# A 4-bit FFN's down projection as plain F32 products, with other engines for the roundings around it

## The diff under test

Chunks 2 and 3 are kept as signed products, no longer chunks 2, 3, 6 and 7. The down projection takes the rounded product and the weights as plain F32, one product in place of three terms; there is no low half of either, and GpSimd no longer splits the weights of it. In the product pass the gate roundings of the kept chunks move to GpSimd (two had been VectorE's, two ScalarE's), ScalarE takes all others, and it has eight buffers for roundings of up where it had four. In the last pass GpSimd rounds gate again for all 20 pieces, and up for the first six; ScalarE rounds up for the others and writes the F32 copy. VectorE makes the rounded products only. The scale of up is worked out a little earlier in the gate pass. Some buffers get other places.

```diff
         def kept(q):
 
-            return q // 2 in (1, 3)
+            return q // 2 == 1
...
+        def up_integers(q):
+
+            return (tui, tui_more)[q % 8 // 4][:, q % 4, :]
 
         def gate_rounded(engine, q):
-            vector = gate_by_vector(q)
-            engine.wait_ge(pi_vector if vector else pi_scalar,
-                           sum(gate_by_vector(i) == vector for i in range(q + 1)))
+            engine.wait_ge(pi_pool if kept(q) else pi_scalar, sum(kept(i) == kept(q) for i in range(q + 1)))
...
         def piece_kept(n):
-            return n % KI in (1, 3)
...
+            return n % KI == 1
+
+        made_again = [n for n in range(4 * KI) if not piece_kept(n)]
...
-            down_rows = wd[0][:, 0:2, :].rearrange("p j d -> p (j d)")
+            old_rows = xT[1][:, 0, 0:512]
...
             def down(tg, t, j):
-                for i, (a, w) in enumerate(TERMS):
-                    last = mm(bank[tg % 2 * 4 + t][:, 0:D], oI[a][:, tg % 2, j, t * P:(t + 1) * P],
-                              wd[w][:, j, :], start=(j == 0 and i == 0), stop=(j == KI - 1 and i == 2))
+                last = mm(bank[tg % 2 * 4 + t][:, 0:D], oI[:, tg % 2, j, t * P:(t + 1) * P], wd[:, j, :],
+                          start=j == 0, stop=j == KI - 1)
                 if j == KI - 1:
                     last.then_inc(down_done, 1)
...
-                    pe.wait_ge(ol_ready, tg * KI + j + 1)
+                    pe.wait_ge(of_ready, tg * KI + j + 1)
...
-            for q in range(4 * KI + 1):
+            for q in range(4 * KI):
...
+            def up_rounding(q):
+                nc.scalar.activation(up_integers(q), up_chunk(q), act_copy if kept(q) else ACT.Abs,
+                                     scale=small[:, 12:13]).then_inc(ui_ready, 1)
 
             act.wait_ge(scale_ready, 2)
-            for q in range(4):
-                nc.scalar.activation(tui[:, q, :], up_chunk(q), act_copy if kept(q) else ACT.Abs,
-                                     scale=small[:, 12:13]).then_inc(ui_ready, 1)
+            for q in range(2):
+                up_rounding(q)
+            sigmoid(4 * KI)
+            for q in range(2, 6):
+                up_rounding(q)
             act.wait_ge(scale_ready, 3)
             for q in range(NCH):
                 if q >= 4:
                     act.wait_ge(o_ready, q - 3)
-                if not gate_by_vector(q):
-                    nc.scalar.activation(tpi[:, q % 4, :], gate_c[:, q * CH:(q + 1) * CH],
-                                         act_copy if kept(q) else ACT.Abs,
-                                         scale=small[:, 21:22] if kept(q) else small[:, 16:17]).then_inc(pi_scalar, 1)
-                if q >= 4:
-                    nc.scalar.activation(tui[:, q % 4, :], up_chunk(q), act_copy if kept(q) else ACT.Abs,
-                                         scale=small[:, 12:13]).then_inc(ui_ready, 1)
-
+                if not kept(q):
+                    nc.scalar.activation(tpi[:, q % 4, :], gate_c[:, q * CH:(q + 1) * CH], ACT.Abs,
+                                         scale=small[:, 16:17]).then_inc(pi_scalar, 1)
+                if 2 <= q < NCH - 4:
+                    up_rounding(q + 4)
+
             for n in range(4 * KI):
-                if n + 3 < 4 * KI:
-                    prepare(n + 3)
-                rounded(act, n)
                 tg, j = n // KI, n % KI
+                act.wait_ge(oi_ready, n + 1)
                 if tg >= 2 and j == 0:
                     act.wait_ge(down_done, 4 * (tg - 1))
-                high(oI[0][:, tg % 2, j, :], oint(n)).then_inc(oh_ready, 1)
+                high(oI[:, tg % 2, j, :], oint(n)).then_inc(of_ready, 1)
+                k = remade(n) + GS
+                if not piece_kept(n) and k < len(made_again):
+                    nc.scalar.activation(tur[:, k % GS, :], up_piece(made_again[k]), act_copy,
+                                         scale=small[:, 12:13]).then_inc(tu_scalar, 1)
...
-                if q + ahead < 4 * KI:
+                if q + ahead < 4 * KI - 1:
                     up_maximum(q + ahead).then_inc(gu_max, 1)
-
-                if q == 4 * KI - ahead:
+                if q + ahead == 4 * KI - 2:
+                    up_maximum(4 * KI - 1).then_inc(gu_max, 1)
                     dve.wait_ge(gu_max, 4 * KI)
                     scale_column(amax[:, 1, 0:4 * KI])
-                if q == 4 * KI - ahead + 1:
+                if q + ahead == 4 * KI - 1:
                     scale_values(2, s1(7), 13, 12, s1(4))
...
-            def gate_rounding(q):
-                wait(dve, o_ready, q - 3)
-                V.tensor_scalar(tpi[:, q % 4, :], gate_c[:, q * CH:(q + 1) * CH], s1(21), None,
-                                ALU.mult).then_inc(pi_vector, 1)
-
-            gate_rounding(3)
             for q in range(NCH):
-                if q == 5:
-                    gate_rounding(7)
                 dve.wait_ge(ui_ready, q + 1)
                 wait(dve, o_ready, q - 1)
+                gate_rounded(dve, q)
                 if kept(q):
-                    gate_rounded(dve, q)
-                    V.tensor_tensor_reduce(unused[:, q % 2, :], tpi[:, q % 4, :], tui[:, q % 4, :], -1.0, 0.0,
+                    V.tensor_tensor_reduce(unused[:, q % 2, :], tpi[:, q % 4, :], up_integers(q), -1.0, 0.0,
                                            ALU.mult, ALU.max, negative(q))
-                    V.tensor_tensor_reduce(up_chunk(q), tpi[:, q % 4, :], tui[:, q % 4, :], 1.0, 0.0,
+                    V.tensor_tensor_reduce(up_chunk(q), tpi[:, q % 4, :], up_integers(q), 1.0, 0.0,
                                            ALU.mult, ALU.max, amax[:, 3, q:q + 1]).then_inc(o_ready, 1)
                 else:
-                    gate_rounded(dve, q)
-                    V.tensor_tensor_reduce(unused[:, q % 2, :], tpi[:, q % 4, :], tui[:, q % 4, :], 1.0, 0.0,
+                    V.tensor_tensor_reduce(unused[:, q % 2, :], tpi[:, q % 4, :], up_integers(q), 1.0, 0.0,
                                            ALU.mult, ALU.max, amax[:, 3, q:q + 1]).then_inc(o_ready, 1)
             dve.wait_ge(o_ready, NCH)
-            def gate_again(k):
-
-                if again_by_scalar(k):
-                    return
-                n = [i for i in range(4 * KI) if not piece_kept(i)][k]
-                remade_free(dve, k - GS)
-                V.tensor_scalar(tgi[:, k % GS, :], gate_piece(n), s1(21), None, ALU.mult).then_inc(ti_vector, 1)
-
             scale_column(amax[:, 3, 0:NCH + sum(map(kept, range(NCH)))])
-            for k in range(2):
-                gate_again(k)
             scale_values(4, s1(9), 18, 19, s1(17))
             V.tensor_scalar(s1(20), s1(18), gates[:, 1:2], None, ALU.mult).then_inc(scale_ready, 1)
             dve.wait_ge(scale_ready, 4)
 
             def o_integers(n):
-                if rounded_by_scalar(n):
-                    return
-                wait(dve, ol_ready, n - OR + 1)
+                wait(dve, of_ready, n - OR + 1)
                 if piece_kept(n):
-                    V.tensor_scalar(oint(n), up_piece(n), s1(19), None, ALU.mult).then_inc(oi_vector, 1)
+                    V.tensor_scalar(oint(n), up_piece(n), s1(19), None, ALU.mult).then_inc(oi_ready, 1)
                     return
                 k = remade(n)
-                again_made(dve, k)
-                dve.wait_ge(tu_ready, k + 1)
-                V.scalar_tensor_tensor(out=oint(n), in0=tgi[:, k % GS, :], scalar=s1(19), in1=ui(k), op0=ALU.mult,
-                                       op1=ALU.mult).then_inc(oi_vector, 1)
+                dve.wait_ge(tg_ready, k + 1)
+                if k < GS:
+                    dve.wait_ge(tu_pool, k + 1)
+                else:
+                    dve.wait_ge(tu_scalar, k - GS + 1)
+                V.scalar_tensor_tensor(out=oint(n), in0=tgi[:, k % GS, :], scalar=s1(19), in1=tur[:, k % GS, :],
+                                       op0=ALU.mult, op1=ALU.mult).then_inc(oi_ready, 1)
 
...
-            for n in range(2):
+            for n in range(4 * KI):
                 o_integers(n)
-            for n in range(4 * KI):
-                tg, j = n // KI, n % KI
-                if n + 4 < 4 * KI and not piece_kept(n + 4):
-                    gate_again(remade(n + 4))
-                if n + 2 < 4 * KI:
-                    o_integers(n + 2)
-                dve.wait_ge(oh_ready, n + 1)
-                low(oI[1][:, tg % 2, j, :], oint(n), oI[0][:, tg % 2, j, :]).then_inc(ol_ready, 1)
-                if tg >= 1 and j in (3, 5):
-                    finish(2 * tg - 3 + j // 2)
+                if n % KI == 5 and n >= KI:
+                    finish(n // KI * 2 - 2)
+                if n % KI == 1 and n >= 2 * KI:
+                    finish(n // KI * 2 - 3)
+            finish(5)
...
             pool.wait_ge(wt_out, 6)
-            for i, (raw, hi, lo) in enumerate(((wuf, wu[0], wu[1]), (wdf, wd[0], wd[1]))):
```

(80 more changed lines are left out.)

## The computation

```python
def act_qdq(x):
    qmax = 2.0 ** (ACT_BITS - 1) - 1.0
    scale = jnp.maximum(jnp.max(jnp.abs(x)) / qmax, 1e-12)
    return jnp.clip(jnp.round(x / scale), -qmax - 1.0, qmax) * scale
...
x = act_qdq(x)
up = act_qdq(x @ lpbq_dequant(w_up).T)
gate = act_qdq(x @ lpbq_dequant(w_gate).T)
sig = fixed_qdq_u16(jax.nn.sigmoid(gate))
gate = act_qdq(gate * sig)
o = act_qdq(gate * up)
return o @ lpbq_dequant(w_down).T
...
x = x + jnp.tanh(g_ffn[0]) * _L0_ffn_ref(_layernorm(x, axis=-1), ...)
```

## Where the time went without the edit

| what | us |
|---|---|
| median of 3 runs | 559.54 (557.16 to 560.11) |
| the profiled execution, span of this core | 555.5 |
| busy over the span: TensorE matmuls, VectorE, ScalarE, GpSimd | 511.7, 403.6, 311.6, 150.3 |
| 490 to 515 us, the product pass with its scales: TensorE, VectorE, ScalarE, GpSimd | 12.8, 24.0, 23.0, 0.0 |
| 519 to 545 us, the most of the down projection: TensorE, VectorE, ScalarE, GpSimd | 26.0, 25.7, 23.9, 0.0 |
| gate roundings of 128x1024 on VectorE in the product pass (L1604), 2 of them | 1.5 |

### Profiler output for the unedited kernel

The page is one execution under the profiler, slowest core; times in us unless marked ns, Lnnn a source line. Parts: engine busy times, 40 slices in busy tenths (PEclk is TensorE's granted clock), DMA queues, the critical chain, the costliest instruction groups (busy, mean ns, idle before and its releaser), DMA issues. The chain is left out here.

```text
span 555.5 us, 10768 instructions
## 1 busy us (share of the span) xinstructions
PE 511.7 (92%) x3936; PEld 456.7 (82%) x3936; DVE 403.6 (73%) x910; ACT 311.6 (56%) x961; POOL 150.3 (27%) x153
## 2 busy tenths in 40 slices
PE   2989999999999999999999999999979999608898
PEld 2978989988998998899899889887857878405897
DVE  5747877566656755765566576888766979999896
ACT  4744543644364263346334436446588469898992
POOL 2310511231221223123114113224323739910000
PEclk9989999999999999999999999999999999958899
DMA  8942000200110110011011001005001000100033
GB/s 313 305 141 78 1 1 28 69 2 1 57 38 0 57 38 0 0 59 35 0 57 38 0 1 40 1 2 171 2 19 39 1 1 0 40 0 1 1 113 114
DMA packets 18494, 25.85 MB, mean 47 GB/s; under 512 B 1233, under 2 KB 15825, under 8 KB 18465
## 3 DMA queue, kind: packets, MB, share of 16 engines
q1 hardware_dynamic: 18208, 25.17, 13.5%
q0 software_dynamic: 256, 0.30, 0.4%
HBM read 21.27 MB, written 4.19 MB: 46 GB/s over the span
## 5 line engine op out<-in xcount | busy, mean ns | idle before, releaser
L1708 POOL TENSOR_TENSOR probs<-probs,rinv 128x512 f32<-128x512 f32 x64 | 66.4, 1043 | 210.9 <-DVE rinv L1270 210.9
L910 ACT ACTIVATE probs<-bank,nmax 128x128 f32<-128x128 f32 x256 | 90.8, 380 | 25.1 <-DVE nmax L1262 25.1
L656 PE MATMUL bank<-wv,ctxT 128*128 128x512 f32 x384 | 95.0, 404 | 1.9 <-ACT qk L884 1.9
L656 PEld LDWEIGHTS bank<-wv,ctxT 128*128 128x128 f32 x384 | 72.2, 191 | 20.5 <-issue 2.4
L648 PE MATMUL bank<-ctxT,wk 128*128 128x256 f32 x672 | 89.0, 282 | 0.0
L648 PEld LDWEIGHTS bank<-ctxT,wk 128*128 128x128 f32 x672 | 83.6, 188 | 0.0
L880 ACT ACTIVATE qk<-bank 128x256 f32<-128x256 f32 (+1 forms) x60 | 24.0, 401 | 95.5 <-PE bank L648 92.8
L1274 DVE COPY pT<-bank 128x512 f32<-128x512 f32 x64 | 41.1, 684 | 42.4 <-PE bank L708 42.2
L910 ACT ACTIVATION_READ_ACCUMULATOR probs<-bank,nmax 128x1 f32 x256 | 56.6, 221 | 0.0
L648 PE MATMUL bank<-xnT,wq 128*128 128x256 f32 x336 | 51.9, 290 | 0.1
L678 PE MATMUL bank<-wout,oT 128*128 128x256 f32 x384 | 47.5, 282 | 0.9 <-DVE oT L1279 0.9
(11 more groups left out here) (169 smaller groups left out, 921.0 us busy)
## 6 DMA issues: line engine op xcount, KB each, us to landing
craw<-in_ctx SPq DMA_DIRECT2D x8, 512.0 KB, 3.5
stage<-in_L_xattn_Wkv SPq DMA_DIRECT2D x8, 512.0 KB, 9.5
xa<-in_x SPq DMA_DIRECT2D x8, 256.0 KB, 2.8
xr<-in_x SPq DMA_DIRECT2D x8, 256.0 KB, 3.1
x_scratch<-y SPq DMA_DIRECT2D x7, 256.0 KB, 2.2
x2all<-x_scratch SPq DMA_DIRECT2D x1, 1536.0 KB, 7.0
xres<-x_scratch SPq DMA_DIRECT2D x6, 256.0 KB, 2.9
out<-yout SPq DMA_DIRECT2D x6, 256.0 KB, 2.2
```

What stands on the lines that cost most here:

```text
L656: last = mm(bk[:, :], ctxT[a][:, k, b * S:(b + 1) * S], wv[w][:, k, h * 512:(h + 1) * 512], start=(k == 0 and i == 0), stop=(k == KC - 1 a ...
L910: nc.scalar.activation(probs[:, p % 2, h, u, :], score_bank[p % 2][h][:, u * S:(u + 1) * S], ACT.Exp, bias=nmax[:, p % 2, h, u:u + 1], acc ...
L1708: G.tensor_tensor(probs[:, p % 2, h, :, :], probs[:, p % 2, h, :, :], rinv[:, p % 2, h, :].rearrange("p (u o) -> p u o", o=1).to_broadcast ...
```

## A guess before measuring

VectorE was taken to bound the product pass and TensorE the down projection. +7.4 (F32 products) - 0.8 (low half) - 2.2 (product pass) + 3 (contention) = +7.4 us on 559.5, about 567 us, range 562 to 572.

## Timing with the edit

New time over old: 1.0095, so slower.

The changed kernel takes 563.0 us (median; 561.75 to 564.79), the kernel before on the same chip 558.4 us: a ratio of 1.0095, 95% interval 1.0070 to 1.0121. It is slower by 0.95%, which is 5.3 us; the two medians lie 4.6 apart. The profiled execution took 560.8 us against 555.5.

The account below looks back on a forecast made before the run.

Parts of the forecast that it names:

- The direction: Whole kernel: the change makes it slower, by +7.4 us; chances slower 0.84, within half a per cent 0.07, faster 0.09.
- the three terms at 378 ns: Down projection before the change: 288 F32R matmuls in 36.3 us, 126 ns each, 378 ns per 128x256 product.
- the F32 term: Down projection: one plain F32 product takes about 455 ns, 96 make 43.7 us, 7.4 us more than now.
- The way to a faster kernel: Value products' halves do not overlap, a 256-column F32 product costs some 250 ns, kernel about 550 us; faster had chance 0.09.
- GpSimd's roundings in the product pass: Product pass: VectorE products meet GpSimd roundings, 14 meetings of 0.3 to 0.4 us, 4 to 5.5 us, counted as 3.
- a gain of 2.2 us in the product pass: Product pass: two second products (2.3 us) and two gate roundings (1.4 us) leave VectorE; ScalarE may run short; 2.2 us gained.
- 0.8 us from the low half no longer made: Start of the down projection: the first piece no longer waits for a low half on VectorE, giving back about 0.8 us.
- The work that left VectorE and ScalarE in the last pass: Down projection: the work leaving ScalarE and VectorE there is off the path, so no gain was counted.

## Review

### Why the prediction was right, and what it had off

**The direction and the main cause.** The prediction held that one plain F32 product costs TensorE more than three F32R terms, and that this puts the kernel on the slower side. It does, and this is what makes the changed kernel slower. With nothing but the down projection of the kernel before changed to one plain F32 product, its 96 products took TensorE 41.7 us in place of 36.3, and the kernel took 563.4 us in place of 557.5. With nothing but three F32R products put back into the changed kernel (all three of the high copies, the low halves left out), the down projection took 34.8 us and the kernel 555.4 us. So the down projection is 5.4 us longer, it begins 0.7 us sooner, and the sum of 4.7 us is what the traces show of the loss of about 5.3; the rest arose earlier, where traces of kernels with the same work differ by as much (0.8 us). In the Trainium skill, "FP8 and Floating Point Precision", section "TensorE Precision Notes", true FP32 takes four passes through the array. The trace bears out the direction: an F32 product of 256 columns takes 434 ns, 3.6 times the 121 ns of one F32R instruction of that size.

**What the F32 products cost depends on the clock that they are compared at.** The prediction took the three terms at 378 ns from the kernel before and did not ask about the clock in that figure. In its trace the first 16 or so instructions of the down projection ran at a granted clock of 0.51 and took about 218 ns each, the others 120. At 1.00 the three terms take 362 ns and the F32 product 434, so over 96 products the price is 6.9 us, as the changed kernel with three F32R products shows; in the kernel before 1.5 us of it were hidden by the slow start. Each kernel has one trace here, so it is not shown how often the clock falls there.

**The size of the F32 term was too large.** The prediction put an F32 instruction of 256 columns at 228 ns (121 of a transpose of 128 columns, 107 for the other 128), a product at 455 ns and the pass at 43.7 us, 7.4 us more than before. Measured are 217 ns for the instruction, 434 ns for a product and 41.7 us for the pass: 5.4 us more than before. So this term was 2.0 us too large; the whole change was forecast at 7.4 us and measured at 5.3. The forecast of 567 us also started from 559.5 us, where the kernel before took 558.4 beside the changed one. The way to a faster kernel that the prediction named, an F32 product of 250 ns if the two halves of the array do not work side by side in the attention's value products, is ruled out by the same 434 ns.

**GpSimd's roundings in the product pass.** The prediction charged 3 us for VectorE products that meet GpSimd roundings, in up to 14 meetings of 0.3 to 0.4 us. The mechanism is there: 6 of 14 products took 1.62 us in place of 1.21, the first one 1.49, about 2.7 us in all (6 x 0.41 + 0.28). Every second product was hit: each GpSimd rounding of 128x512 was stretched too and lasted 2.72 us, as long as two products; alone it takes 0.69. With the roundings held back until the pass was over, all products but the first went at 1.21 to 1.23 us. The kernel gained less than the 2.5 us of these six, only 1.4 in the trace, since ScalarE then fed the pass too slowly (0.68 us of wait) and the next pass's roundings had to be made later (from the last product's end to the down projection 3.38 us in place of 3.06). In the Trainium skill, "SBUF — State Buffer", section "Who interferes with whom", a VectorE instruction with two SBUF inputs contends with a GpSimd instruction that reads SBUF; the products are of that kind, and their 1.62 us in place of 1.21 agree.

**Before the down projection.** The prediction summed a gain of 2.2 us in the product pass, 3 us of contention and 0.8 us from the low half no longer made, which is nothing. Measured is 0.70 us sooner, from the same load in both kernels. The product pass starts 0.89 us later: the gate roundings of ScalarE had to wait behind those of up, and the scale itself came 0.31 us later. From the first product to the last one's end it is 0.26 us shorter (18.81 against 19.07 us), and from the last product's end to the first down instruction 1.33 us shorter (3.06 against 4.39 us), more than the 0.8 expected: from the start of the first rounded product to TensorE it is 1.04 us shorter (1.59 against 2.63) without the low half, and the two gate roundings that VectorE made there before are gone. With GpSimd's roundings for the last pass held back the product pass took 17.1 us, 1.9 less than before, so the 2.2 us of gain was about the right size, and the stretching took most of it back. What limits the pass then is ScalarE: GpSimd took over one gate rounding of VectorE's and one of ScalarE's, ScalarE took VectorE's other one, and so ScalarE makes 22 roundings of 128x1024 for this pass, 1.04 us apart, before and after.

**The work that left VectorE and ScalarE in the last pass bought nothing,** as the prediction said: TensorE was the limit there before and after. With one F32 product the pass takes 41.7 us with all of that work and 41.7 without it, and in the changed kernel VectorE waits 16.4 us for TensorE.

### What to carry to other kernels

Where TensorE sets a pass, fewer instructions are not less time: one plain F32 product of 256 columns takes 434 ns, and three F32R terms of the same size 362 (121 each), both at a granted clock of 1.00. Splitting into high and low pays here, as the other engines have the time to make the low half: in the kernel before VectorE was busy for 25.7 of 26 us, and from 520 us on TensorE still did an instruction every 120 ns. Before a price is taken from a row, look at the granted clock of its stretch: 126 ns per instruction were 120 and a slow start. Work moved to GpSimd was not free beside VectorE products with two inputs, so look at the length of VectorE's two-input instructions in the stretch that it moves into.

### What the runs showed of the hardware that was not expected

Back-to-back VectorE products and GpSimd roundings did not simply take turns. Seven roundings of 128x512 ran at 2.72 us each beside the products and at 0.69 us alone, while only every second product was stretched, by 0.41 us, less than a rounding takes alone. Timeline of GpSimd in the changed kernel across the end of the products, whose last one ends at 513.3 us:

```profile
508.40 2.72 POOL L1749 TENSOR_SCALAR tur<-up,small 128x512 int16<-128x512 f32 x1
511.10 2.72 POOL L1746 TENSOR_SCALAR tgi<-gate,small 128x512 int16<-128x512 f32 x1
513.79 0.69 POOL L1749 TENSOR_SCALAR tur<-up,small 128x512 int16<-128x512 f32 x1
514.46 0.69 POOL L1746 TENSOR_SCALAR tgi<-gate,small 128x512 int16<-128x512 f32 x1
```

So GpSimd lost 2 us for each 0.4 us that VectorE lost; the runs do not show why. And a plain F32 instruction of 256 columns took 217 ns, less than two F32R ones at 121 ns each.
